# Int4 weight preparation of a gated cross-attention block: rounding through PSUM and a new order of the steps

**Profile.** The page is one execution under the profiler, slowest core; times in us unless marked ns, Lnnn a source line. Parts: engine busy times, 40 slices in busy tenths (PEclk is TensorE's granted clock), DMA queues, the critical chain, the costliest instruction groups (busy, mean ns, idle before and its releaser), DMA issues.

```text
span 817.5 us, 13657 instructions
## 1 busy us (share of the span) xinstructions
PE 624.4 (76%) x4488; PEld 356.4 (44%) x4488; DVE 636.1 (78%) x1227; ACT 363.7 (44%) x459; POOL 327.8 (40%) x332
## 2 busy tenths in 40 slices
PE   0650067888888888654799999999999259999997
PEld 0540044455454545443355555555555134444443
DVE  0899869678787878787678878878885789999990
ACT  0562167898988888852211121121121124333331
POOL 6945521455555555421312112112110256666631
PEclk9885579899999999895799999999999769999999
DMA  5843651122222121146200000000000001111111
GB/s 152 344 173 135 211 187 52 34 75 67 71 66 81 57 81 58 35 130 206 69 35 1 0 0 0 0 0 0 1 26 1 0 0 53 51 64 51 51 53 65
DMA packets 35827, 55.93 MB, mean 68 GB/s; under 512 B 6240, under 2 KB 20576, under 8 KB 35280
## 3 DMA queue, kind: packets, MB, share of 16 engines
q1 hardware_dynamic: 31648, 37.19, 14.0%
q0 software_dynamic: 4144, 18.29, 6.3%
HBM read 30.94 MB, written 18.22 MB: 60 GB/s over the span
## 4 chain that ended last, share of the span: by engine, by line
DVE 46%; PE 27%; issue 12%; ACT 7%; DMA 3%; POOL 2%; DVEq 1%; SPq 1%; POOLq 0%; ACTq 0%
PE PS L928 19%; DVE H L1372 4%; DVE XG L1661 3%; DVE XG L1662 3%; DVE mixed L1346 3%; DVE XG L1264 2%; DVE H L1268 2%; DVE mixed L1697 2%; PE PS L747 2%; ACT H L1094 2%; DVE w_gu L1300 1%; DVE H L1365 1%; POOL w_down L475 1%; ACT H L1066 1%; DVE H L1279 1%
## 5 line engine op out<-in xcount | busy, mean ns | idle before, releaser
L928 PE MATMUL PS<-w_gu,mixed 128*128 128x464 f16 (+1 forms) x1152 | 230.1, 359 | 5.6 <-DVE mixed L1565 4.6
L928 PEld LDWEIGHTS PS<-w_gu,mixed 128*128 128x128 f16 x1152 | 112.4, 98 | 115.1 <-issue 8.8
L980 PE MATMUL PS<-w_down,qa_all 128*128 128x512 f16 (+1 forms) x352 | 105.4, 381 | 0.0
L512 POOL TENSOR_TENSOR H<-H 128x1024 f16<-128x1024 f32 x32 | 78.5, 2452 | 57.4 <-ACT H L1100 56.7
L1346 DVE TENSOR_REDUCE mixed<-PS 128x2 f32<-128x1024 f32 x64 | 78.0, 1218 | 9.1 <-PE PS L747 4.2
L571 POOL TENSOR_TENSOR qa_all<-qa_all,a_blk 128x512 f32<-128x512 f32 x16 | 16.9, 1057 | 156.1 <-DVE qa_all L1486 156.1
L1174 ACT ACTIVATE mixed<-PS,sc 128x464 f32<-128x464 f32 (+1 forms) x48 | 30.6, 637 | 105.4 <-PE PS L928 105.4
L1094 ACT ACTIVATE H<-PS 128x1024 f32<-128x1024 f32 x64 | 65.7, 1026 | 19.4 <-PE PS L772 18.1
L1572 DVE SCALAR_TENSOR_TENSOR H<-PS,sc,mixed 128x464 f32 (+3 forms) x48 | 33.3, 694 | 45.2 <-ACT mixed L1174 45.0
L1100 ACT CAST H<-H 128x1024 f16<-128x1024 f32 x64 | 66.9, 1046 | 1.5
L980 PE MATMUL PS<-w_down,mixed 128*128 128x512 f16 (+1 forms) x176 | 66.9, 380 | 0.0
(11 more groups left out here) (184 smaller groups left out, 1198.5 us busy)
## 6 DMA issues: line engine op xcount, KB each, us to landing
H<-XG SPq DMA_DIRECT2D x192, 32.0 KB, 1.8
wt_scratch<-H SPq DMA_DIRECT2D x10, 512.0 KB, 2.7
H<-in_x SPq DMA_DIRECT2D x16, 256.0 KB, 5.1
qa_all<-in_ctx_in SPq DMA_DIRECT2D x16, 256.0 KB, 2.7
x_scratch<-H SPq DMA_DIRECT2D x16, 256.0 KB, 2.0
xt_scratch<-H SPq DMA_DIRECT2D x16, 256.0 KB, 3.0
xg<-x_scratch SPq DMA_DIRECT2D x16, 256.0 KB, 2.7
out_y<-xg SPq DMA_DIRECT2D x16, 256.0 KB, 2.1
```

What stands on the lines that cost most here:

```text
L512: nc.gpsimd.tensor_tensor(p_lo[slot], p32[half], p_hi[slot], ALU.subtract).then_inc(p_lower_ready[half], 1)
L928: last = nc.tensor.matmul(PS[:, 2 * w + slot, 0:w_n], a[u][:, jt * P:(jt + 1) * P], b[:, cc:cc + w_n], start=(k == 0), stop=(k == 3 * NT - 1))
L980: last = nc.tensor.matmul(PS[:, 6 + u, :], a[u][0:r, it * P:(it + 1) * P], b[0:r, it * N:(it + 1) * N], start=(k == 0), stop=(k == 3 * IT ...
```

**Old kernel.**

| What | Value |
|---|---|
| Median of 3 runs | 821.5 us (820.27 to 821.54) |
| The profiled execution: its own time, its span | 819.53 us, 817.5 us |
| Mean granted TensorE clock, share of full speed | 0.916 |
| Busy: PE, PEld, DVE, ACT, POOL | 624.4, 356.4, 636.1, 363.7, 327.8 us |
| 26 to 86 us: DVE, ACT, POOL busy of 60 us | 59.36, 29.76, 38.48 us |
| 86 to 111 us: DVE, ACT, POOL busy of 25 us | 20.80, 9.24, 12.65 us |
| 111 to 120 us: PE, DVE, ACT busy of 9 us | 5.18, 3.56, 3.56 us |

**Task.**

```python
# x, ctx: (32, 64, 512).  Weights w_gate, w_up: (1376, 512), w_down: (512, 1376)
def _int4_block_qdq(w):                       # blocks of 16 along the last axis
    wb = w.reshape(out, C // 16, 16)
    s = maximum(max(abs(wb), axis=-1) / 7.0, 1e-8)
    return (round(clip(wb / s, -8.0, 7.0)) * s).reshape(out, C)
...
x = x + tanh(g_xattn) * (gamma * attention(layernorm(x), ctx) + ctx)
A, g = quant_act(layernorm(x))                # fp8 blocks, reordered columns
h = silu(A @ Wg.T * g) * (A @ Wu.T * g)       # Wg, Wu, Wd through _int4_block_qdq
Am, gm = quant_act(h)
x = x + tanh(g_ffn) * (Am @ Wd.T * gm)
```

**Change tried.** The rounded values go from ScalarE into PSUM (banks 4 to 6 for the first four items, then banks 4, 5 and 6, 7 in turn), and VectorE's last step, now two items behind, reads them there and writes SBUF. GpSimd sets its constants one piece after each of the last eleven divisions, waiting for the division. The powers and the halves of the down weights move behind the scales of the layer norm, and the first four down transposes stand before the first projection on TensorE. A buffer of the projections moves to a tile of its own.

```diff
-        qk_hl = [XG[:, (8 + i) * N:(9 + i) * N].bitcast(F16) for i in range(2)]
+        h_blk = sb("h_blk", [P, TILES * HB])
+        qk_hl = [h_blk[:, i * N:(i + 1) * N].bitcast(F16) for i in range(2)]
...
+        def rounded_w(k):
+            w, r, b0, nb = w_items[k]
+            b, n = (4, 3) if k < NT else (4 + 2 * (k % 2), 2)
+            return PS[0:r, b:b + n, :].rearrange("p b c -> p (b c)")[:, 0:nb * BLK]
...
+            def attention_constants(k):
+                if k == 0:
+                    nc.gpsimd.memset(inv_scale, 1.0 / MAX_SCALE)
+                    nc.gpsimd.memset(ident16, 0.0).then_inc(ident_zeroed, 1)
+                    pool.wait_ge(ident_zeroed, 2)
+                    nc.gpsimd.affine_select(out=ident16, in_=ident16, compare_op=ALU.not_equal, fill=1.0, base=0,
+                                            pattern=[[-1, P]], channel_multiplier=1).then_inc(constants_set, 1)
+                    pool.wait_ge(constants_set, 1)
+                elif k < 9:
+                    n = (k - 1) // 2
+                    if k % 2 == 1:
+                        nc.gpsimd.memset(k_st[n][3 * QK:3 * QK + 3, :], MAX_SCALE).then_inc(constants_set, 1)
+                    else:
+                        nc.gpsimd.memset(q_st[n][3 * QK:3 * QK + 3, :], LN_P_SCALE / MAX_SCALE).then_inc(constants_set, 1)
+                    pool.wait_ge(constants_set, k + 1)
+                else:
+                    u = k - 9
+                    nc.gpsimd.memset(v_hi[u], 1.0)
+                    nc.gpsimd.memset(v_lo[u], 0.0).then_inc(constants_set, 1)
+                    pool.wait_ge(constants_set, u + 10)
+
             for k, (w, r, b0, nb) in enumerate(w_items):
                 pool.wait_ge(w_scaled, k + 1)
                 nc.gpsimd.tensor_tensor(blk(w), blk(w), bc(wr[0:r, b0:b0 + nb], nb), ALU.mult).then_inc(w_divided, 1)
+                if k >= NT:
+                    pool.wait_ge(w_divided, k + 1)
+                    attention_constants(k - NT)
...
-            pe.wait_ge(gu_staged, IT)
-            pe.wait_ge(w_quantised, NT)
-            for it in range(IT):
-                r = rows(it)
-                if it >= 4:
-                    pe.wait_ge(w_upper, it - 3)
-                    pe.wait_ge(w_lower, it - 3)
-                for ot in range(NT):
-                    last = nc.tensor.transpose(PS[0:r, 2 + it % 4, ot * P:(ot + 1) * P],
-                                               WDR[:, ot * HID + it * P:ot * HID + it * P + r], ident[:, :])
-                last.then_inc(w_back, 1)
+            def down_weights_back(first, last):
+                for it in range(first, last):
+                    r = rows(it)
+                    pe.wait_ge(gu_staged, IT)
+                    pe.wait_ge(w_quantised, NT + IT)
+                    if it >= 4:
+                        pe.wait_ge(w_upper, it - 3)
+                        pe.wait_ge(w_lower, it - 3)
+                    for ot in range(NT):
+                        last_t = nc.tensor.transpose(PS[0:r, 2 + it % 4, ot * P:(ot + 1) * P],
+                                                     WDR[:, ot * HID + it * P:ot * HID + it * P + r], ident[:, :])
+                    last_t.then_inc(w_back, 1)
...
+            down_weights_back(0, 4)
             project_q(0, 0)
-            gate_up_weights_back(0, 3)
             project_k(0, 0)
-            gate_up_weights_back(3, 6)
+            down_weights_back(4, IT)
+            gate_up_weights_back(0, 6)
...
             def round_w(k):
                 w, r, b0, nb = w_items[k]
                 act.wait_ge(w_divided, k + 1)
-                nc.scalar.activation(w, w, ACT.Identity, bias=ROUND[0:r, :]).then_inc(w_rounded, 1)
+                act.wait_ge(down_staged, NT)
+                free = k if k < NT else max(NT, k - 1)
+                if free > 0:
+                    act.wait_ge(w_quantised, free)
+                nc.scalar.activation(rounded_w(k), w, ACT.Identity, bias=ROUND[0:r, :]).then_inc(w_rounded, 1)
...
-            gate_up_weights_upper(0, 3)
+            down_weights_upper(0, 4)
             qk_upper(0, 0)
             normalise(1, 0)
-            gate_up_weights_upper(3, 6)
+            down_weights_upper(4, IT)
+            gate_up_weights_upper(0, 6)
...
-            for k in range(len(w_items) + 3):
+            for k in range(len(w_items) + 2):
...
-                if k >= 3:
-                    w0, r0, b00, nb0 = w_items[k - 3]
-                    dve.wait_ge(w_rounded, k - 2)
-                    stt(blk(w0), blk(w0), -ROUND_INT, bc(ws[0:r0, b00:b00 + nb0], nb0), ALU.add, ALU.mult).then_inc(w_quantised, 1)
+                if k >= 2:
+                    w0, r0, b00, nb0 = w_items[k - 2]
+                    dve.wait_ge(w_rounded, k - 1)
+                    stt(blk(w0), blk(rounded_w(k - 2)), -ROUND_INT, bc(ws[0:r0, b00:b00 + nb0], nb0), ALU.add, ALU.mult).then_inc(w_quantised, 1)
...
-            gate_up_weights_lower(0, 3)
+            dve.wait_ge(w_max_all, 1)
+            wv.step(ts(W_POW.bitcast(I32), W_POW.bitcast(I32), EXPONENT, None, ALU.bitwise_and))
+            wv.step(nc.vector.reciprocal(W_UP, W_POW))
+            wv.step(ts(W_DOWN, W_POW, 1.0 / W_TOP, None, ALU.mult))
+            ts(W_UP, W_UP, W_TOP, None, ALU.mult).then_inc(w_power, 1)
+            dve.wait_ge(w_power, 1)
+            down_weights_lower(0, 4)
             qk_lower(0, 0)
-            gate_up_weights_lower(3, 6)
+            down_weights_lower(4, IT)
+            gate_up_weights_lower(0, 6)
```

More of the change, by code:

```diff
@@ L196, in flamingo_block @@
         sg = [mixed[:, 2 * NT * P + 464 * i:2 * NT * P + 464 * (i + 1)] for i in range(2)]
-        h_blk = sb("h_blk", [P, TILES * HB])
         h_top = sb("h_top", [P, TILES])
@@ L1030, in _, with down_weights_upper @@
                 round_w(k)
[L1031 to L1036, removed]
+            def down_weights_upper(first, last):
+                act.wait_ge(w_power, 1)
+                for it in range(first, last):
+                    r = rows(it)
+                    act.wait_ge(w_back, it + 1)
+                    nc.scalar.activation(wd_hi[0:r, it * N:(it + 1) * N], PS[0:r, 2 + it % 4, :], ACT.Identity,
+                                         scale=W_UP[0:r, 1:2]).then_inc(w_upper, 1)
             def gate_up_weights_upper(first, last):
@@ L1280, in _, with down_weights_lower @@
             wv.step(last)
[L1282 to L1292, removed]
+            def down_weights_lower(first, last):
+                for it in range(first, last):
+                    r = rows(it)
+                    dve.wait_ge(w_upper, it + 1)
+                    stt(wd_lo[0:r, it * N:(it + 1) * N], PS[0:r, 2 + it % 4, :], W_UP[0:r, 1:2],
+                        wd_hi[0:r, it * N:(it + 1) * N], ALU.mult, ALU.subtract).then_inc(w_lower, 1)
             def gate_up_weights_lower(first, last):
```

**Effect.** New time over old: 0.9886, so faster.

The changed kernel takes 809.19 us, median of 4 runs (807.63 to 812.71), against 820.88 us before (816.93 to 821.54); the ratio is 0.9886, 95% interval 0.9854 to 0.9919. By the medians that is 11.7 us; the ratio, with its 1.1%, stands for 9.4 us of 820.88 us, so the size is less sure than the direction.

A forecast was written before the change was run, and what follows sets the result against it. Weight preparation was taken to be limited by VectorE, busy nearly without a break from 24 to 102 us. Saving 8 us in the quantising loop and 4 us behind it gave 821.5 - 8 - 4 = 809.5 us, range 803 to 816 us.

The forecast's parts named there:

- the multiply by the scales no longer waits for GpSimd's division: Quantising loop: with one operand in PSUM the multiply does not wait for GpSimd, about 1.2 instead of 2.10 us.
- The period of an item: Quantising loop: period falls from 3.78 to 3.35 us, constants after divisions included; 0.43 us on eight items.
- The first seven items: Start of the quantising loop: items no longer wait behind the constants, about 3 us saved.
- The tail of the loop: End of the quantising loop, where division and multiply delay one another: 2 us saved.
- The order behind the loop: Behind the loop: layer scales go ahead, down-weight work fills VectorE's 4.86 us wait for projection and transposes; 4 us saved.
- the sum of 12 us: Whole kernel: 8 us from the quantising loop and 4 us from the order behind it, taken off 821.5 us.
- The way to slower: Loop: PSUM frees nothing, memsets add in eleven periods, one buffer stalls rounding; 6 and 1 us lost, 4 gained: 824.5 us; 6% slower.
- The milder form: Quantising loop: the multiply's wait for the division stays and the memsets hide; near 816 us, no chance of its own.

**Why the prediction was right.**

The prediction gave 809.5 us in a range of 803 to 816 us; the change made the kernel take 809.19 us, against 820.88 us before.

**Main cause: the multiply by the scales no longer waits for GpSimd's division.** That step of the prediction held. With both operands in SBUF the multiply took 2.10 us and ended 1.09 us behind the division that ran beside it; with one operand in PSUM it takes 1.21 us within the division. Both directions were run. The kernel before with only this added, for 11 of the 15 items, took 810.48 us (ratio 0.9889, interval 0.9836 to 0.9943), by the ratio as much as the whole change gives; the changed kernel with only this undone took 815.57 us (0.9972, 0.9949 to 0.9995). That the whole change gives no more than its one part is at least in part because of a loss inside it, the memsets between the divisions (below). The Trainium skill, "SBUF — State Buffer", section "Who interferes with whom", says that a VectorE instruction with two SBUF inputs contends with a GpSimd instruction that reads SBUF, and one with at most one SBUF input, outside the modes that use two ports, does not. The traces agree: 2.16 us beside the division with two SBUF inputs, 1.21 us with one.

**The period of an item.** The prediction took 2.9 us for the freed loop and added 0.45 us for VectorE's small step that makes the scales and meets a memset of constants, 3.35 us in all, from a wider step of 0.60 us beside a memset in the kernel before. Measured were 3.30 us, with that step at 0.59 instead of 0.18 us, and 2.89 us once the constants stood ahead of the divisions. The same section says that in its two-port modes, which the scale step's kind can enter, VectorE shuts GpSimd out or is shut out by it; that a memset of 0.52 us holds a step of 0.18 us up to 0.59 us agrees, though no row shows the mode in which the step ran.

**The first seven items: a fair size, the wrong cause.** The prediction counted 3 us, because divisions would no longer wait behind the constants. The eighth item's maxima started at 52.54 us before, at 50.96 us in the changed kernel's trace and at 49.70 us in that of the same loop with the old order behind it: 1.6 and 2.8 us. The two differ by when the gathered weights landed (36.02 and 34.76 us, 35.01 us before). But the cause was not the one given. The first division did start at 26.60 instead of 29.89 us; with only the rounding put back into SBUF it did so too, and the eighth item's maxima started at 52.55 us, no earlier than before. With the constants ahead again and the rounding in PSUM they started at 49.52 us. So these microseconds, too, came from the multiplies freed of the division (1.58 us on items of 1376 values in the changed kernel, 2.47 us before), and moving the constants gained nothing.

**The tail of the loop: too small.** The prediction gave 2 us where division and multiply delay one another at the end. From the fifteenth item's maxima to the statistics it took 12.26 us before and takes 9.16 us: 3.1 us. The last two divisions took 3.91 and 3.92 us before and take 1.93 us each. The terms of the loop, 1.6, 3.4 (seven periods at 0.49 us) and 3.1 us, add up to the 8.1 us traced, 9.3 us with 2.8 us for the first term. The prediction had 3, 3.4 (eight at 0.43 us) and 2, which is 8.4, and wrote 8.

**The order behind the loop: mis-sized.** The prediction gave 4 us, for a wait of 4.86 us filled with down-weight work. Traced were 2.2 us. The term left out a transfer: the gathered gate/up weights, whose gathers GpSimd issues only after the loop, had not landed, and TensorE waited 2.60 us for them. Part of that is the constants' doing: with them ahead of the divisions the first gather was issued 2.84 instead of 4.20 us behind the start of the statistics, and the wait was 1.15 us. In that kernel it took 45.0 us from the start of the statistics to the end of the last half, and 50.6 us in the kernel before with only PSUM added, which has the constants ahead and the old order; part of that difference is clock. So the 4 us were not out of reach, but in the changed kernel they were not there. With the old order put back alone the kernel took 810.46 us against 809.19 us (ratios 0.9915 and 0.9886, with intervals that overlap), too little to resolve; its trace has the wait of 4.79 us back and no wait for the transfer. That the sum of 12 us came within 0.3 us of the 11.7 us by the medians is luck: an order term too large stands against a tail too small, preparation in the profiled execution ended 10.3 us earlier, the ratio stands for 9.4 us, and executions of the changed kernel alone spread over 5 us (807.63 to 812.71 us).

**The way to slower** (the PSUM operand frees nothing, the memsets come on top, and one PSUM buffer stalls the rounding) did not happen in its first part. Its second part was real and hidden in the gain: the memsets between divisions cost 0.41 us a period, and with them ahead of the divisions the kernel took 802.94 us (ratio 0.9809, 0.9762 to 0.9855). The single buffer showed once, where ScalarE's second rounding began 0.4 us behind the end of its division, right after VectorE's first multiply. The milder form, in which the wait stays and the memsets hide, was given 816 us. The prediction's own terms make that 821.5 - 4 = 817.5 us, and no working for 816 is given. The kernel with only the rounding put back into SBUF is that case: its memsets ran beside the waiting multiply, the scale step stayed at 0.18 us, and it took 815.57 us.

**What to carry to other kernels.**

Where VectorE combines two SBUF tensors beside a long GpSimd operation, compare the ends of the two rows: if VectorE's ends nearly one free duration behind GpSimd's (here 1.08 to 1.09 us, for 1.21 us free), the wait is inside its row and shows as busy time, not as idle time. An intermediate that ScalarE writes anyway can then go to PSUM, which here cut 0.9 us from each such step at no cost to ScalarE (1.15 us before, 1.12 us after). Small GpSimd work is not free to scatter either: here its memsets between divisions cost about 3.7 us in the loop and delayed the gathers behind it. Put such work where VectorE has no short SBUF step to run and no transfer of GpSimd's stands behind it.

**What the runs showed of the hardware that was not expected.**

A memset on GpSimd does not hold up the multiply with two SBUF operands: with rounding in SBUF the multiply ended 1.08 us behind its division although a memset of 0.52 us began 0.07 us after the division's end. The small scale step is held up beside one (0.59 us for 0.18 us). The first agrees with the Trainium skill, "SBUF — State Buffer", section "Who interferes with whom", by which a GpSimd instruction that only writes SBUF does not contend with such a multiply.

Who waits is not always who started later by the rows. In the kernel before, at the fifteenth item's block maxima (L1264 the maxima, L498 GpSimd's division, L1268 the multiply, L1271 the scale step):

```profile
79.02 1.16 DVE L1264 TENSOR_REDUCE XG<-H 96x64 f32<-96x1024 f32 x1
79.18 3.91 POOL L498 TENSOR_TENSOR H<-H,XG 128x1024 f32<-128x1024 f32 x1 [1.85 <-DVE XG L1273]
80.09 1.20 DVE L1268 SCALAR_TENSOR_TENSOR H<-H,XG 128x1024 f32<-128x1024 f32 x1
81.22 1.92 DVE L1271 TENSOR_SCALAR XG<-XG 96x64 f32<-96x64 f32 x1
```

The division's row starts at 79.18, 0.91 us before the multiply's, yet the multiply took its free 1.20 us and the division 3.91 us, twice its usual 1.93 us; the scale step then took 1.92 us, to the division's end. With the rounding put back into SBUF the same place went the same way (multiply 1.21 us, division 3.47 us). Why it went the other way than the periods before it was not tried. With the multiply's operand in PSUM the division beside the fifteenth item's maxima takes 1.93 us, which is part of the 3.1 us won at the tail.
